# Routed expert outputs: per-token gathers summed on GpSimd in place of a one-hot matrix product

**Profile.** One profiled execution on the slowest core, in us unless ns is written; L12 is line 12 of the kernel. 1 busy time (PEld: TensorE's weight loads), 2 busy tenths in 40 slices (PEclk: granted clock), 3 DMA queues, 4 the chain that ended last, 5 costly groups with the idle time before them and its releaser, 6 DMA issues. The chain is left out here.

```text
span 1297.3 us, 22435 instructions
## 1 busy us (share of the span) xinstructions
PE 1035.5 (80%) x7224; PEld 622.7 (48%) x7224; DVE 786.5 (61%) x2354; ACT 554.6 (43%) x1728; POOL 353.7 (27%) x498
## 2 busy tenths in 40 slices
PE   4595959675446698999999999999999999994690
PEld 3473738472112345555554555455455545442360
DVE  5777776674223247667667776677767667745222
ACT  3223233321001156565556556466746656651110
POOL 0000000003116254542452354245325511200204
PEclk9696868777567789988898898799879879857696
DMA  7610002006985200000000000000000000000344
GB/s 243 171 53 0 20 0 101 0 21 188 278 228 189 78 7 1 8 11 8 5 10 10 0 10 10 0 10 10 10 0 10 10 6 5 5 5 5 99 144 150
DMA packets 27855, 68.73 MB, mean 53 GB/s; under 512 B 5634, under 2 KB 17700, under 8 KB 24356
## 3 DMA queue, kind: packets, MB, share of 16 engines
q1 hardware_dynamic: 20644, 54.05, 14.1%
q0 software_dynamic: 3200, 9.43, 2.4%
q10 hardware_dynamic: 3968, 4.72, 1.1%
HBM read 56.14 MB, written 12.06 MB: 53 GB/s over the span
## 5 line engine op out<-in xcount | busy, mean ns | idle before, releaser
L1011 ACT ACTIVATE pc<-bank,nm 128x128 f32<-128x128 f32 x1024 | 294.6, 384 | 142.4 <-DVE nm L1214 142.2
L1214 DVE TENSOR_REDUCE nm<-bank 128x4 f32<-128x512 f32 x256 | 175.6, 686 | 100.8 <-PE bank L1385 98.5
L1359 PE MATMUL bank<-idn,pc 128*128 128x128 f32 x1024 | 194.2, 320 | 32.5 <-DVE pcT L1195 26.2
L1359 PEld LDWEIGHTS bank<-idn,pc 128*128 128x128 f32 x1024 | 124.9, 158 | 181.2 <-issue 113.8
L1385 PE MATMUL bank<-kb,qT 32*128 32x512 f32 x512 | 167.1, 733 | 0.7 <-ACT pc L1011 0.7
L125 POOL TENSOR_SCALAR onehot<-iota_t,idx1f 128x128 bf16<-128x128 f32 x256 | 150.0, 609 | 8.7 <-POOLq L941 4.5
L1209 DVE TENSOR_TENSOR bank<-bank,mk 128x512 f32<-128x512 f32 x128 | 88.7, 693 | 104.5 <-PE bank L1385 101.6
L1371 PE MATMUL bank<-pcT,vv 128*32 128x128 f32 x2048 | 121.4, 313 | 0.4 <-DVE pcT L1195 0.4
L992 ACT ACTIVATE pcT<-bank 128x512 f32<-128x512 f32 x128 | 77.8, 608 | 77.5 <-PE bank L1359 77.3
L883 POOL TENSOR_TENSOR rot<-qk,sinv 128x256 f32<-128x256 f32 x16 | 9.8, 614 | 352.2 <-ACT qk L970 352.2
L1195 DVE COPY pcT<-bank 128x512 f32<-128x512 f32 x128 | 87.8, 686 | 26.8 <-PE bank L1359 24.5
(11 more groups left out here) (231 smaller groups left out, 1606.6 us busy)
## 6 DMA issues: line engine op xcount, KB each, us to landing
wgu<-in_w_gu SPq DMA_DIRECT2D x16, 1408.0 KB, 28.8
wd<-in_w_d SPq DMA_DIRECT2D x16, 704.0 KB
rows<-row SPq DMA_DIRECT2D x16, 160.0 KB, 1.8
rows<-zrow SPq DMA_DIRECT2D x20, 128.0 KB
X<-in_x SPq DMA_DIRECT2D x4, 512.0 KB, 5.2
shared<-in_ctx SPq DMA_DIRECT2D x4, 512.0 KB, 6.2
cT<-in_ctxT SPq DMA_DIRECT2D x16, 128.0 KB, 2.0
w1s<-in_w SPq DMA_DIRECT2D x8, 256.0 KB, 3.2
```

Source lines behind the costliest of these rows:

```text
L1011: last = sc.activation(pr[u % 4][:, h, :], score[u % 4][:, h * P:(h + 1) * P], ACT.Exp, bias=nm[:, u % 4, h:h + 1])
L1214: v.tensor_reduce(nm[:, u % 4, :], sp4, axis=AX.X, op=ALU.max, negate=True).then_inc(s["nm_ready"], 1)
L1359: last = t.transpose(trp[:, h * P:(h + 1) * P], pr[w % 4][:, h, :], idn[:, :])
```

**Starting point.**

- time, median of 3 runs: 1303.38 us (1277.65 to 1310.28)
- the profiled execution's own time: 1299.11 us
- its span: 1297.3 us
- its mean granted TensorE clock: 0.812
- PE busy: 1035.5 us (80%)
- DVE busy: 786.5 us (61%)
- ACT busy: 554.6 us (43%)
- POOL busy: 353.7 us (27%)
- first one-hot matmul starts: 428.1 us
- DMA share from 290 to 430 us: 0.71

**Reference program.**

```python
# layer 0, attention over the 256 channels, then
logits = x @ gate_w.T                                  # 2048 tokens, 64 experts
topk_w, topk_i = top_k(softmax(logits), 6)
pos = rank of each (token, choice) within its expert   # valid when pos < 32
buf[expert, pos] = x[token]                            # 64 x 32 slots of 256
y = (silu(buf @ w_gate) * (buf @ w_up)) @ w_down       # per expert, inner width 176
routed = sum over the 6 choices of y[expert, pos] * topk_w * valid
x = x + tanh(g_ffn[0]) * (routed + shared_expert(x))
# layer 1: 32-head attention per batch of 128 tokens, against the 128 tokens
# themselves (with mask) and against 128 context rows; then a top-1 mixture of
# 8 experts with a capacity of 320 slots each
```

**Change tried.** Stage 1: POOL computes, for each token, the six slots that its chosen experts gave it (`slots6`); a choice over capacity points to a row of zeros. Stage 2: the scaled outputs go to memory as float32 (`yslots`), stored from ScalarE's queue; the split into three parts is gone. Stage 3: POOL fetches six rows per token with six indirect DMAs, two batches ahead, and adds them; DVE reads the sum from SBUF. The one-hot matrix and its matmuls are gone. In stage 4 two gathers share a semaphore, and DVE waits for both.

```diff
+    yslots = nc.dram_tensor("yslots", [SLOTS1 + 1, H], F32, kind="Internal").ap()
...
-        shared = sb("shared", [P, B * 3 * H], BF16)
-        parts = shared[:, :].rearrange("p (j k h) -> p j k h", k=3, h=H)
+        slots6 = sb("slots6", [P, B + 1, K1], U32)
...
-        iota_t = sb("iota_t", [P, P])
-        onehot = [sb(f"onehot{p}", [P, SLOTS1 // P, P], BF16) for p in range(2)]
...
-        def which_slots(nc, pool, count, p):
-
-            for j in range(SLOTS1 // P):
-                nc.gpsimd.tensor_scalar(onehot[p][:, j, :], iota_t[:, :], idx1f[:, j:j + 1], None, ALU.is_equal).then_inc(pool_done, count.one())
-            pool.wait_ge(pool_done, count.n)
-            nc.gpsimd.tensor_scalar(iota_t[:, :], iota_t[:, :], float(P), None, ALU.add).then_inc(pool_done, count.one())
-            pool.wait_ge(pool_done, count.n)
-            pool.sem_inc(one_ready, 1)
...
+                    def token_slots(it, p):
+
+                        pool.wait_ge(s["cumc_ready"], it * W1 + p + 1)
+                        gp.tensor_tensor(code[:, :], cumc[:, p, :], first_slot[:, :], ALU.add).then_inc(pool_done, did.one())
+                        gp.tensor_scalar(over[:, :], cumc[:, p, :], float(CAP1), 2.0 * SLOTS1, ALU.is_gt, ALU.mult).then_inc(pool_done, did.one())
+                        pool.wait_ge(pool_done, did.n)
+                        gp.tensor_tensor(code[:, :], code[:, :], over[:, :], ALU.add).then_inc(pool_done, did.one())
+                        pool.wait_ge(pool_done, did.n)
+                        for k in range(K1):
+                            gp.tensor_scalar(chosen[:, k, :], iota_e[:, :], i8f[:, p, k:k + 1], None, ALU.is_equal).then_inc(pool_done, did.one())
+                        pool.wait_ge(pool_done, did.n)
+                        pool.sem_inc(s["coded"], 1)
+                        gp.tensor_tensor(chosen[:, :, :], chosen[:, :, :], code[:, :].unsqueeze(1).to_broadcast([P, K1, E1]), ALU.mult).then_inc(pool_done, did.one())
+                        pool.wait_ge(pool_done, did.n)
+                        n = E1 // 2
+                        while n:
+                            gp.tensor_tensor(chosen[:, :, 0:n], chosen[:, :, 0:n], chosen[:, :, n:2 * n], ALU.add).then_inc(pool_done, did.one())
+                            pool.wait_ge(pool_done, did.n)
+                            n //= 2
+                        gp.tensor_scalar(slot6f[:, :], chosen[:, :, 0], float(SLOTS1), None, ALU.min).then_inc(pool_done, did.one())
+                        pool.wait_ge(pool_done, did.n)
+                        gp.tensor_copy(slots6[:, bass.ds(it * W1 + p, 1), :], slot6f[:, :].unsqueeze(1)).then_inc(pool_done, did.one())
+
+                    with pool.Fori(0, NIT) as it:
+                        for p in range(W1):
+                            token_slots(it, p)
+                        pool.wait_ge(pool_done, did.n)
+                        pool.sem_inc(pool_done, -did.restart())
...
+                        dve.wait_ge(s["coded"], it * W1 + 1)
...
+                            dve.wait_ge(dve_done, did.n)
+                            dve.sem_inc(s["cumc_ready"], 1)
                             if 1 <= p <= 2:
 
-                                dve.wait_ge(dve_done, did.n)
                                 slots_of(it + 1, p - 1)
...
-                    for p in range(2):
-                        which_slots(nc, pool, did, p)
-                    pool.wait_ge(pool_done, did.n)
-                    pool.sem_inc(pool_done, -did.restart())
...
+                        if r:
+                            store(it, r - 1)
+                        if not has1 or r == R2 - 1:
+                            store(it, r)
+
+                    def store(it, r):
+                        act.wait_ge(s["y_taken"], it * R2 + r + 3)
+                        act.dma_start(yslots[bass.ds((it * R2 + r) * P, P), :], yy[r][:, :]).then_inc(y_out[r], 16)
 
                     rows(1, 0)
                     rows(2, 1)
                     gates(1, 0)
                     steps(act, step)
+                    for r in range(R2):
+                        act.wait_ge(y_out[r], 16 * (NIT + 1))
...
-                        v.tensor_scalar(yy[q][:, :], pb[6 + q][:, 0:H], ws[:, q:q + 1], None, ALU.mult).then_inc(dve_done, did.one())
+                        dve.wait_ge(y_out[r], it * 16 + 16)
+                        v.tensor_scalar(yy[r][:, :], pb[6 + q][:, 0:H], ws[:, q:q + 1], None, ALU.mult).then_inc(dve_done, did.one())
                         dve.wait_ge(dve_done, did.n)
                         dve.sem_inc(s["y_taken"], 1)
-                        part = [parts[:, bass.ds(j, 1), k, :].rearrange("p a h -> p (a h)") for k in range(3)]
-                        v.tensor_copy(part[0], yy[q][:, :]).then_inc(dve_done, did.one())
-                        dve.wait_ge(dve_done, did.n)
-                        v.tensor_tensor(yy[q][:, :], yy[q][:, :], part[0], ALU.subtract).then_inc(dve_done, did.one())
-                        dve.wait_ge(dve_done, did.n)
-                        v.tensor_copy(part[1], yy[q][:, :]).then_inc(dve_done, did.one())
-                        dve.wait_ge(dve_done, did.n)
-                        v.tensor_tensor(part[2], yy[q][:, :], part[1], ALU.subtract).then_inc(dve_done, did.one())
...
+                    def gather(b):
+
+                        gp.tensor_copy(idx6[:, :], slots6[:, bass.ds(b, 1), :].rearrange("p a k -> p (a k)")).then_inc(pool_done, did.one())
+                        pool.wait_ge(pool_done, did.n)
+                        for k in range(K1):
+                            pool.indirect_dma_start(yk[:, k, :], None, yslots, bass.IndirectOffsetOnAxis(ap=idx6[:, k:k + 1], axis=0),
+                                                    bounds_check=SLOTS1, oob_is_err=False).then_inc(yk_in, 16)
+
+                    def combine(b):
+
+                        pool.wait_ge(yk_in, b * (16 * K1) + 16 * K1)
+                        gp.tensor_tensor(yk[:, 0:3, :], yk[:, 0:3, :], yk[:, 3:6, :], ALU.add).then_inc(pool_done, did.one())
+                        pool.wait_ge(pool_done, did.n)
+                        gp.tensor_tensor(yk[:, 0, :], yk[:, 0, :], yk[:, 1, :], ALU.add).then_inc(pool_done, did.one())
+                        pool.wait_ge(pool_done, did.n)
+                        pool.wait_ge(s["comb_taken"], b + 1)
+                        gp.tensor_tensor(comb[:, :], yk[:, 0, :], yk[:, 2, :], ALU.add).then_inc(pool_done, did.one())
+                        pool.wait_ge(pool_done, did.n)
+                        pool.sem_inc(s["comb_ready"], 1)
...
                     def turn(b, p, has1, has2, end2, scattered, scored):
                         if has2:
-                            pool.wait_ge(s["comb_ready"], b + 1)
-                            pool.sem_inc(pool_passed, 1)
-                            which_slots(nc, pool, did, p)
+                            gather(b + 2)
                         if has1:
                             rope(b + 1)
                         if end2:
@@ -922,14 +973,20 @@
                         if has1:
                             keys(b + 1, 1 - p, 1, scored)
                             keys(b + 1, 1 - p, 0, None)
+                        if has2:
+                            combine(b + 2)
                         if end2:
 
                             pool.wait_ge(xn4_out[p], scattered)
                             pool.sem_inc(s["x4_free"], 1)
 
+                    gather(0)
+                    combine(0)
+                    gather(1)
                     rope(0)
                     keys(0, 0, 1, None)
                     keys(0, 0, 0, None)
+                    combine(1)
...
-                            v.scalar_tensor_tensor(batch(b), mb_[:, 0:H], tanh_g[:, 2:3], batch(b), ALU.mult, ALU.add).then_inc(s["norm_done"], norm.one())
+                            v.scalar_tensor_tensor(batch(b), comb[:, :], tanh_g[:, 2:3], batch(b), ALU.mult, ALU.add).then_inc(s["norm_done"], norm.one())
...
-                    def combine(b, p, j0, j1):
-
-                        if j0 == 0:
-                            pe.wait_ge(one_ready, b + 1)
-                        for j in range(j0, j1):
-                            for k in range(3):
-                                last = t.matmul(mb_[:, 0:H], onehot[p][:, j, :], parts[:, j, k, :], start=j == 0 and k == 0, stop=j == N2 - 1 and k == 2)
-                        if j1 == N2:
-                            last.then_inc(s["comb_ready"], 1)
-
-                    def hook(k, b, p, loads, has1, has2, end1, end2):
-
-                        if has1 and k == 0:
-                            combine(b + 1, 1 - p, 11, N2)
+                    def hook(k, b, p, loads, has1, end1, end2):
+
                         if end2 and k == 2:
-                            if has1:
-                                pe.wait_ge(s["comb_taken"], b + 2)
                             pe.wait_ge(s["x4_ready"], b - 1)
...
```

(82 more changed lines are left out.)

**Outcome.** New time over old: 1.0561, so slower.

The changed kernel takes 1354.31 us (median of 4 runs, 1349.26 to 1360.82), the kernel before in the runs beside it 1295.55 us (4 runs, 1277.65 to 1310.28). The ratio is 1.0561, with a 95% interval of 1.0457 to 1.0666: slower by 5.6% (by the two medians 4.5%). The profiled execution of the changed kernel took 1360.82 us, that of the kernel before 1299.11 us.

A forecast was written before the change was run, and what follows sets the result against it. The prediction took TensorE as the limit for most of a stage-3 turn and VectorE in its masked half. It summed 1303 - 52 + 26 = 1277 us, with a range of 1238 to 1312 us.

The forecast's parts named there:

- 26 us of additions: Added on the path: +13 us at the end of stage 1, +10 us at the start of stage 3, +3 us for stores.
- The gain of 3.5 us per turn, 52 us in all: Stage 3 turns: 5.8 us of matmuls removed per batch, 3.5 us counted as gained, about 52 us over 15 turns.
- its opposite way: Stage 3: TensorE, less densely busy, spends more time at the 0.50 clock; turn gain lost, 26 us stay, 1328 us.
- POOL's load in a turn hardly changes: Stage 3 turns: 9.7 us of one-hot pieces go, some 9 us of gathers and adds come; this moves nothing.
- +13 us at the end of stage 1: POOL's slots for the last four batches take 28 us against 15 us VectorE and TensorE still need; stage 2's gathers wait.
- +10 us at the start of stage 3: First sum waits for six gathers, landing and three adds, about 11 us plus POOL's fills, where matmuls took 5.8 us.
- +3 us for the stores of stage 2: The last store of stage 2 must land, and the stores share DMA engines with the weights: +3 us.

**Why the prediction was wrong.**

**The main cause.** The prediction set a gain of 52 us in stage 3 against 26 us of additions. The turns of stage 3 became only 12 us shorter, and the additions came to 73 us. The largest addition that an experiment isolates is the slot work that POOL does at the end of stage 1, ahead of the gathers that feed the first expert: it put 25.6 us between VectorE's last cast and the first expert matmul. With that work alone moved behind those gathers, the stretch fell from 33.7 to 8.3 us (8.1 before the change). That kernel took 1319.8 us, 1.011 of the kernel before, but in part because stage 1 ran at its old pace in it, 23.7 us less, which the move doesn't explain. With three edits together, this move, VectorE's loop back at about its old place in the program and the added waits of stage 1 taken out, the kernel took 1299.87 us, 0.992 [0.986, 0.998] of the kernel before. So the loss lies in what the change adds around the turns: 25.6 us of it are shown, 23.9 us in stage 1 have no shown cause, and the other 23 us are spread over stage 2, the start of stage 3 and the end. Fetching and adding the rows cost the turns nothing that shows: with gathers and sums in place and dead matmuls of the product's size put back, a turn took 45.3 us, before the change 45.5.

**The gain of 3.5 us per turn, 52 us in all: right at equal clock, then in part given back.** This is the step that failed by most, 40 us: the sum counted 3.5 us in each of 15 turns and put the clock at nothing, and the turns gained 12.1 us in all. Turns with the same time at the granted clock of 0.50 (1.2 GHz) are 2.6 to 3.7 us shorter without the product (44.0 to 40.3 us at about 6.5 us, 47.0 to 44.4 at about 14). But TensorE, with less to do, spends more of a turn there: 15.8 us in place of 10.6 in the kernel with the three edits, 14.6 in the changed kernel. In the kernel before, 13.7 in place of 6.8 us at 0.50 made a turn 3.0 us longer, 0.44 us each; so 5.2 us more cost an estimated 2.3 us per turn. What is left, 1.7 us, makes the 26 us by which the turns of the kernel with the three edits are shorter (713.3 to 687.0); the changed kernel lost some more of it to the pauses below. Putting 81 us of matmuls back that nothing uses, at the product's places, made the turns 18.8 us longer and brought the time at 0.50 down to 9.9 us per turn. The prediction had named this as its opposite way ("TensorE, less densely busy, spends more of each turn at the 0.50 clock"), with the whole gain lost and 1328 us (1303 + 26 is 1329); by the estimate about half was lost to it. That the clock's share is 2.3 us per turn is worked out from the lengths of the turns; no run held the clock fixed. The Trainium skill, "TensorE: Matmul & The Clock Gate", section "Loop structure matters more than you think", says that the loop nest decides whether matmuls stay at full clock. The trace agrees: with the same loops, 0.82 was granted in 11 turns without the dead matmuls and 0.89 with them.

**Not foreseen: VectorE's code comes in again at each jump of the loop.** Five pauses of 3.8 to 4.0 us, 19.3 us in 11 turns. 25 instructions that do nothing, put ahead of the loop so that it begins at its old place, took the pauses away and the fetches from 29 to 6, and the turns went from 701.2 to 691.9 us. Across the kernels without the product the turns take 698 to 711 us with the pauses and 687 to 692 without, in the means 14 us; two executions of the changed kernel alone differ by 10 us (701.2 and 711.2), so 9 to 14 us of the gain is as near as this comes. The change hardly touches the loop's length (some 300 instructions); it shortened the program ahead of it. Gathers alone do not stop VectorE, as that kernel has them too. But each pause begins 1.3 to 1.4 us after the start of the first of a turn's six gathers, and the DMA share around one of them was 0.37 and then 0.89: how long a pause would be without gathers, no run shows.

**"POOL's load in a turn hardly changes": right.** In 11 turns POOL is busy for 202.7 us, before it was 207.5.

**+13 us at the end of stage 1: right place, half the size.** VectorE and TensorE did need the 15 us that were estimated (15.3). The term that was mis-sized is POOL's slots: 40.4 us for four batches in place of 28. A batch takes 8.1 us alone (estimated: 7), and the first took 16, because its operations stood behind VectorE's comparisons: 2.56 us in place of 0.44 for one and 2.37 in place of 0.32 for the next, each ending just after a comparison of 2.29 us, and 6.15 us in place of 2.30 for six additions.

**+10 us at the start of stage 3: right** (10.5 us; six gathers 1.30 us apart, landing, and three adds of 1.8, 0.7 and 0.7 us; in the six other executions with the gathers 11 to 14 us).

**+3 us for the stores of stage 2: not shown.** Stage 2 became 5.8 us longer, but with the same stores it took 112.7 to 120.6 us in the kernels whose slots were moved and 120.4 to 131.3 us in those where they were not, against 121.8 before. The 5.8 us go with more time at 0.50 (78 to 97 us), and their cause is open.

**Not foreseen: stage 1 itself, +23.9 us.** The sum had put it at nothing. Its last three iterations took 72 to 77 us in place of 68, the slower of them with 51 and 55 us at 0.50 in place of 34. The changed kernel, run again, had two such iterations once more, behind one of 67.8 us. In a slow iteration 17.1 us at the clock of 1.00 are followed by 30.7 us at 0.50 (157 to 188 us); in the kernel with the 25 idle instructions, whose stage 1 is the same, the clock stays at 1.00 for 30.7 us there (134 to 164 us). Taking out the waits that the change adds there brought 67 to 69 us, but two other kernels that keep these waits ran at 68 too. So the waits aren't shown to be the cause, and what sends the clock the one way or the other stays open.

**Not foreseen: the end, +7.1 us.** At the end of stage 3 POOL's drain instruction takes 9.2 us in place of 1.36, in every profiled kernel with the 96 gathers. What it waits for was not tried.

**What to carry to other kernels.**

Work moved to an engine "with idle time" is judged at the stage's end, not by its busy share: POOL's slots cost 25.6 us at the end of stage 1, where the next stage's loads stand behind them in the same queue; put behind these loads they cost nothing there (8.3 us in place of 33.7, and stage 2 did not grow). When matmuls are taken out of a stage whose clock moves between its two levels, set turns with equal time at the lower level side by side, and then ask how that time changes; here about half of the gain, by the estimate above, was lost in this way. And look for "issue" pauses at loop jumps after any edit that moves a loop in its engine's program.

**What the runs showed of the hardware.**

- A loop of some 300 VectorE instructions ran without a pause when it began at that engine's instruction 705 or 712, and paused 3.8 to 4.0 us at each jump back when it began at 680; the fetches are of 8 KB each, on the queue q14. The Trainium skill, "Runtime: NRT & Kernel Launch", section "Instruction fetch mechanics", says that a taken branch whose target isn't in the window of code held by the engine forces a fetch before execution goes on. The pauses agree with that; the page gives blocks of 16 KiB, and in the trace the fetches that come and go with VectorE's loop are of 8 KB.
- A POOL operation of 0.44 us on 64 elements took 2.56 us beside a VectorE comparison of 2.29 us that reads two tiles in SBUF. The Trainium skill, "SBUF — State Buffer", section "SBUF: two separate sides", has VectorE with two SBUF inputs and a GpSimd operation that reads SBUF share a lock that the first holds for its whole instruction. The trace agrees: the comparison ended at 306.68 us, and the POOL operation beside it at 306.98.
- POOL's drain at the end of a stage with 96 gathers of 128 rows took 9.2 us, in the kernel without them 1.36 us.
- Removing 64 us of matmuls from 11 turns lowered TensorE's busy time by 30 to 33 us only in the kernel with the three edits (442.65 us against 473.11 with the dead matmuls and 475.39 before the change), while the granted clock fell from 0.89 and 0.88 to 0.82; in the changed kernel, with 0.84, it was 40 us (435.05).
